# Second layer of a two-layer block: heads taken in pairs, scores on two row strips, f32 value products on two column halves

**Profile.** The page is one execution under the profiler, slowest core; times in us unless marked ns, Lnnn a source line. Parts: engine busy times, 40 slices in busy tenths (PEclk is TensorE's granted clock), DMA queues, the critical chain, the costliest instruction groups (busy, mean ns, idle before and its releaser), DMA issues.

```text
span 520.4 us, 7583 instructions; the slowest of 8 cores (499.5 to 520.4 us)
## 1 busy us (share of the span) xinstructions
PE 432.8 (83%) x3019; PEld 309.3 (59%) x3019; DVE 302.9 (58%) x519; ACT 231.7 (45%) x414; POOL 189.3 (36%) x124
## 2 busy tenths in 40 slices
PE   3797799999996744478882879998999899999986
PEld 2576566666671201037582558886877678777875
DVE  3373874355136666847835266665666666775653
ACT  0350132345433104016520346765778776655563
POOL 6691000000001100106985991395000895697000
PEclk9987555578888565668995699999999999999999
DMA  7014300000052000000000000000000000000000
GB/s 204 26 49 116 79 1 1 1 2 3 2 182 62 1 0 0 0 1 1 1 0 2 0 0 2 1 0 1 0 3 1 0 1 0 2 1 0 1 1 21
DMA packets 6130, 10.02 MB, mean 19 GB/s; under 512 B 1296, under 2 KB 4432, under 8 KB 5712
## 3 DMA queue, kind: packets, MB, share of 16 engines
q1 hardware_dynamic: 5520, 8.34, 5.9%
q10 hardware_dynamic: 576, 1.20, 0.8%
HBM read 6.13 MB, written 0.26 MB: 12 GB/s over the span
## 4 chain that ended last, share of the span: by engine, by line
PE 56%; DVE 18%; POOL 12%; ACT 7%; issue 5%; DMA 1%; POOLq 0%; DVEq 0%; ACTq 0%
PE pair L1224 48%; PE pair L1569 4%; POOL fp_w L599 3%; DVE probs L1063 2%; POOL fp_y L597 2%; DMA xs<-x 1%; ACT probs L758 1%; DVE red L1069 1%; POOL st L485 1%; DVE tmp L876 1%; PE pair L1339 1%; POOL fp_z L593 1%; ACT L758 1%; PE pair L1579 1%; POOL fp_z L591 1%
## 5 line engine op out<-in xcount | busy, mean ns | idle before, releaser
L1166 DVE TENSOR_TENSOR pt_lo<-pair,pt_hi 128x512 fp32r<-128x512 f32 x80 | 53.8, 689 | 41.1 <-ACT pt_hi L766 41.1
L766 ACT ACTIVATE pt_hi<-pair 128x512 fp32r<-128x512 f32 x80 | 46.1, 597 | 50.7 <-PE pair L1569 50.7
L1149 DVE TENSOR_REDUCE nm<-pair 128x1 f32<-128x1024 f32 (+1 forms) x64 | 52.3, 817 | 12.1 <-PE pair L1224 12.1
L758 ACT ACTIVATE probs<-pair,nm 128x1024 f32<-128x1024 f32 (+1 forms) x64 | 50.7, 793 | 8.5 <-DVE nm L1149 8.4
L1224 PE MATMUL pair<-pt_hi,vhl 128*128 128x256 f32 (+2 forms) x128 | 49.6, 404 | 2.6 <-DVE pt_lo L1166 2.6
L1224 PE MATMUL pair<-x_hi,y_hi 128*128 128x512 f32 x96 | 41.6, 433 | 9.9 <-DVE y_lo L1143 5.4
L687 ACT ACTIVATE probs<-pair 128x1024 f32<-128x1024 f32 x28 | 28.7, 1025 | 46.7 <-PE pair L1224 46.7
L534 POOL TENSOR_TENSOR x<-work,cst 128x512 f32<-128x512 f32 x3 | 3.1, 1040 | 125.6 <-PE pair L1224 125.6
L1569 PE MATMUL pair<-cst,probs 128*128 128x128 f32 x320 | 45.4, 272 | 0.9 <-DVE hh L1186 0.9
L599 POOL TENSOR_SCALAR fp_w<-fp_a 128x704 f32<-128x704 f32 (+2 forms) x20 | 43.2, 2162 | 1.8
L583 POOL TENSOR_TENSOR fp_a<-fp_a,qsc 128x704 f32<-128x704 f32 (+2 forms) x4 | 5.9, 1487 | 96.6 <-DVE qsc L900 55.0
(11 more groups left out here) (268 smaller groups left out, 992.5 us busy)
## 6 DMA issues: line engine op xcount, KB each, us to landing
wts<-wtab SPq DMA_DIRECT2D x1, 1216.0 KB, 13.5
hw<-head_w SPq DMA_DIRECT2D x1, 1024.0 KB, 4.9
wo<-wo_t SPq DMA_DIRECT2D x2, 512.0 KB, 8.9
qst<-q_hi SPq DMA_DIRECT2D x8, 96.0 KB, 2.3
kst<-k_hi SPq DMA_DIRECT2D x8, 96.0 KB, 2.3
cst<-ctab ACTq DMA_DIRECT2D x1, 523.0 KB, 10.5
xs<-x SPq DMA_DIRECT2D x1, 512.0 KB, 7.4
wv<-wv_t SPq DMA_DIRECT2D x1, 512.0 KB, 6.0
```

The lines of the kernel that those rows point to most:

```text
L758: act.activation(pb[i % 2][:, P_AT[j]:P_AT[j] + WIDTH[j]], scores_of(j), ACT.Exp, bias=nm1[:, i % 2, j:j + 1], accum_out=dn1[:, i % 2, j:j ...
L766: act.activation(pt_hi[n % NPT][:, P:5 * P], t_bank(p, g), ACT.Copy).then_inc(t_hi, 1)
L1149: dve.tensor_reduce(nm1[:, i % 2, j:j + 1], scores_of(j), X, ALU.max, negate=True).then_inc(s_max, 1)
L1166: dve.tensor_tensor(pt_lo[n % NPT][:, P:5 * P], t_bank(p, g), pt_hi[n % NPT][:, P:5 * P], ALU.subtract).then_inc(t_lo, 1)
```

**Timings so far.**

| | us |
|---|---|
| time, median of 3 runs | 523.24 (519.83 to 523.75) |
| the profiled execution, span of the slowest core (core 6) | 520.4 |
| the other cores' spans | 499.5 to 512.1 |
| PE busy on core 6 | 432.8 (83%) |
| DVE, ACT, POOL busy on core 6 | 302.9, 231.7, 189.3 |
| second layer's loop on core 6, first score to last store issued | 292.7 to 517.7 |

**Reference program.**

```python
    xn = _layernorm(x, axis=-1)
    s = _L1_attn_ref(xn, wq, wk, wv, wo)        # 16 heads of 64, causal softmax over the sequence
    g = _silu(_L1_ffn_ref(xn, w_gate, w_up, w_down))
    x = x + s * g
...
    q, k, v = (proj(wq), proj(wk), proj(wv))
    scores = jnp.einsum('bhqd,bhkd->bhqk', q, k) * scale
    scores = jnp.where(causal, scores, -jnp.inf)
    probs = jax.nn.softmax(scores, axis=-1)
    out = jnp.einsum('bhqk,bhkd->bhqd', probs, v)
    return jnp.einsum('bse,he->bsh', out.transpose(0, 2, 1, 3).reshape(B, S, -1), wo)
...
    gate = fp4_linear(x, w_gate)                # x and w rounded in blocks of 16 to a 4-bit grid
    y = fp4_linear(x, w_up)
    h = jax.nn.silu(gate) * y
    return fp4_linear(h, w_down)
```

**Modification.** Heads are taken in pairs: `for i in range(NPAIR + 1)` with 8 pairs. The pair is heads i and i + 8, one on SBUF partitions 0 to 63 and one on 64 to 127.

- Keys and queries are now projected (`project_k`, twice 512 columns; `project_q`, once), f32, for both heads in one matmul, and each is split in a hi part by ACT and a lo part by DVE. `G`, `x_hi`, `x_lo`, `proj_y` go.
- `scores(i, n)`: the same three products, each 64 rows deep; the two heads' matmuls alternate, on rows 0 to 63 and 64 to 127, into different banks.
- Value products are plain f32 on the transposed probabilities, 64 columns wide; the two heads' matmuls alternate between output partitions 0 to 63 and 64 to 127 of `bank(6)`. `pt_hi`, `pt_lo`, `vhl` go.
- So each transposed bank has one eviction: ACT those of head 0, DVE those of head 1. Same for the values of a pair (one bank each).
- Banks 4, 5 and 7 are one ring (`BANKS1`): every projection, transpose bank, row-sum bank, output and feed-forward result takes the next bank in a fixed queue and waits until the bank's last user is drained (`take`).
- The output is projected in two rounds of four pairs (`project_out(0)` in iteration 5, `project_out(1)` at the very end), from `oT`, instead of after every head.
- Silu is computed as x * (1 + tanh(x/2)) / 2: `Tanh` on ACT, two combined multiplies on DVE.
- The feed-forward jobs move: w0 at pair 1; w1, w2, xqT, g0, u0, g1, u1 at 2; g2, u2, g3, u3 at 3; hqT and down in the last iteration. `fp4_parts` are at 1, 3 and 5.

The diff, cut to its core (new waits, queue and order are shown whole on PE; on ACT and DVE only what is computed differently):

```diff
-X_AT = {1: "w0", 2: "w1", 3: "w2", 4: "xqT", 5: "gu0", 6: "gu1", 7: "gu2", 8: "gu3", 13: "hqT0", 14: "hqT1", 15: "hqT2"}
-X_JOBS = list(X_AT.values()) + ["down"]
+X_AT = {1: ("w0",), 2: ("w1", "w2", "xqT", "g0", "u0", "g1", "u1"), 3: ("g2", "u2", "g3", "u3"),
+        NPAIR: ("hqT0", "hqT1", "hqT2", "down")}
+GO = 4
...
+def queue_of_banks():
+    out = [("k", 0, 0), ("k", 0, 1), ("q", 0)]
+    for i in range(NPAIR + 1):
+        if i:
+            out += [("T", i - 1, u) for u in range(6)]
+        if i == GO + 1:
+            out.append(("o", 0))
+        if i:
+            out += [("T", i - 1, u) for u in range(6, 8)]
+        if i + 1 < NPAIR:
+            out += [("k", i + 1, 0), ("k", i + 1, 1)]
+        if i:
+            out += [("T", i - 1, 8), ("T", i - 1, 9)]
+        if i + 1 < NPAIR:
+            out.append(("q", i + 1))
+        if i:
+            out.append(("r", i - 1))
+        if i < NPAIR:
+            out += [("v", i, 0), ("v", i, 1)]
+        out += [("x", name) for name in X_AT.get(i, ())]
+    out.append(("o", 1))
+    return out
+BANKS1 = queue_of_banks()
...
+        def bank1(key):
+            return bank((4, 5, 7)[BANK1_AT[key] % 3])
...
-                    act.activation(pt_hi[n % NPT][:, P:5 * P], t_bank(p, g), ACT.Copy).then_inc(t_hi, 1)
...
+                    act.activation(pt[0][n % NPT][:, :], bank1(key), ACT.Copy).then_inc(bank_by_a, 1)
...
-                        act.activation(sg[:, int(name[2]) % 2, :], bank(4)[:, 0:FI], ACT.Silu).then_inc(x_by_a, 1)
...
+                        act.activation(sg[:, t % 2, :], m[:, 0:FI], ACT.Tanh, scale=0.5).then_inc(ffn_tanh, 1)
...
+                    dve.tensor_copy(pt[1][n % NPT][:, :], bank1(key)).then_inc(bank_by_v, 1)
...
+                        link(dve.scalar_tensor_tensor(hh[:, t, :], sg[:, t % 2, :], 1.0, bank1(key)[:, 0:FI],
+                                                      ALU.add, ALU.mult))
...
+                        dve.scalar_tensor_tensor(hh[:, t, :], hh[:, t, :], 0.5, bank1(key)[:, 0:FI],
+                                                 ALU.mult, ALU.mult).then_inc(h_ready, 1)
...
+                def take(key):
+                    k = BANK1_AT[key]
+                    if k >= 3:
+                        bank_taken(pe, BANKS1[k - 3])
+                    return bank1(key)
+                def project_k(i, a):
+                    mm(take(("k", i, a)), wkT[:, i, :], xnT[:, a * 512:(a + 1) * 512]).then_inc(filled1, 1)
+                def project_q(i):
+                    mm(take(("q", i)), wqT[:, i, :], xqT[:, :]).then_inc(filled1, 1)
+                def project_v(i, a):
+                    m = take(("v", i, a))
+                    w = wv[:, :].rearrange("p (h k e) -> p k h e", h=2, e=E1)[:, i, :, :]
+                    for t in range(4):
+                        ins = mm(m[:, t * P:(t + 1) * P].rearrange("p (h e) -> p h e", h=2),
+                                 xnT[:, (4 * a + t) * P:(4 * a + t + 1) * P], w)
+                    ins.then_inc(filled1, 1)
...
                 def scores(i, n):
                     j = SLOTS[n]
                     if n == 0:
-                        pe.wait_ge(y_lo_ready, i + 1)
+                        bank_taken(pe, ("q", i))
                         if i:
-                            pe.wait_ge(s_exp, i * TQ)
-                    if n == 1 and i:
-                        pe.wait_ge(v_lo, min(4 + i, 16))
-                    if n >= 2:
-                        pe.wait_ge(s_exp, i * TQ + 1)
+                            pe.wait_ge(s_exp, i * TQ * 2)
+                    else:
+                        pe.wait_ge(s_exp, (i * TQ + min(n, 2)) * 2)
                     w = WIDTH[j]
-                    S = scores_of(j)
+                    kh, kl, qh, ql = (s[i % 2] for s in (k_h, k_l, q_h, q_l))
                     y = slice(j * P, (j + 1) * P)
                     for at in range(0, w, 512):
                         to = min(w, at + 512)
-                        mm(S[:, at:to], y_hi[:, y], x_hi[:, at:to], stop=False)
-                        mm(S[:, at:to], y_hi[:, y], x_lo[:, at:to], start=False, stop=False)
-                        mm(S[:, at:to], y_lo[:, y], x_hi[:, at:to], start=False)
-                    mm(S[:, w - 2 * P:w], ident_b[:, :], causal_b[:, :], start=False, skip_group_check=True)\
-                        .then_inc(s_full, 1)
+                        for part, (qq, kk) in enumerate(((qh, kh), (qh, kl), (ql, kh))):
+                            for h in range(2):
+                                rows = slice(E1 * h, E1 * h + E1)
+                                mm(scores_of(h, n)[:, at:to], qq[rows, y], kk[rows, at:to], start=(part == 0),
+                                   stop=(part == 2))
+                    for h in range(2):
+                        mm(scores_of(h, n)[:, w - 2 * P:w], ident_b[:, :], causal_b[:, :], start=False,
+                           skip_group_check=True).then_inc(s_full, 1)
...
+                def transposes(p, u):
+                    g, h = u // 2, u % 2
+                    m = take(("T", p, u))
+                    pe.wait_ge(s_exp, (p * TQ + TQ - 1 - min(j for _, j in GROUPS[g])) * 2 + h + 1)
                     at = 0
                     for kb, j0 in GROUPS[g]:
                         for j in range(j0, TQ):
...
+                            ins = pe.transpose(m[:, at:at + P], pb[p % 2][h][:, P_AT[j] + kb * P:P_AT[j] + (kb + 1) * P],
+                                               ident)
                             at += P
...
+                    ins.then_inc(filled1, 1)
...
                 def pv(p, g):
                     n = p * NG + g
-                    pe.wait_ge(t_lo, n + 1)
-                    if g == 0 and p:
-                        pe.wait_ge(o_ready, p)
-                    if g == 0 and p == 0:
-                        pe.wait_ge(zeroed, 2 * NPT)
-                    if g == 0 and p % VH == 0:
-                        pe.wait_ge(v_lo, p + 4)
-                    at = P
+                    for h in range(2):
+                        bank_taken(pe, ("T", p, 2 * g + h))
+                    if g == 0:
+                        for a in range(2):
+                            bank_taken(pe, ("v", p, a))
+                        if p:
+                            pe.wait_ge(o_ready, p)
+                    at = 0
                     for k, (kb, j0) in enumerate(GROUPS[g]):
                         to = at + (TQ - j0) * P
-                        wide_at, j1 = (at - P, j0 - 1) if j0 == 3 else (at, j0)
-                        for part in (pt_hi, pt_lo):
-                            ins = mm(bank(6)[:, j1 * P:TQ * P], vhl[p // VH % 2][:, kb, p % VH, :],
-                                     part[n % NPT][:, wide_at:to], start=(g == 0 and k == 0 and part is pt_hi),
-                                     skip_group_check=True)
+                        for h in range(2):
+                            ins = mm(bank(6)[E1 * h:E1 * h + E1, j0 * P:TQ * P], vp[p % 2][:, kb, E1 * h:E1 * h + E1],
+                                     pt[h][n % NPT][:, at:to], start=(g == 0 and k == 0), skip_group_check=True)
                         at = to
                     ins.then_inc(pv_done, 1)
...
+                def project_out(go):
+                    m = take(("o", go))
+                    for p in range(GO * go, GO * go + GO):
+                        pe.wait_ge(o_ready, p + 1)
+                        for t in range(TQ):
+                            ins = mm(m[:, t * C:(t + 1) * C], oT[:, p % GO, t * P:(t + 1) * P], wo[:, p, :],
+                                     start=(p == GO * go and t == 0), skip_group_check=True)
...
+                for i in range(NPAIR + 1):
                     p = i - 1
...
+                    if i < NPAIR:
                         scores(i, 0)
...
+                    if i:
+                        for u in range(3):
+                            transposes(p, u)
+                        pv(p, 0)
+                        transposes(p, 3)
+                        transposes(p, 4)
+                        pv(p, 1)
+                        transposes(p, 5)
+                    if i == GO + 1:
+                        project_out(0)
+                    if i < NPAIR:
+                        scores(i, 1)
+                    if i:
+                        transposes(p, 6)
+                        pv(p, 2)
+                        transposes(p, 7)
+                    if i + 1 < NPAIR:
+                        project_k(i + 1, 0)
+                        project_k(i + 1, 1)
+                    if i:
+                        transposes(p, 8)
+                        transposes(p, 9)
+                    if i < NPAIR:
+                        scores(i, 2)
+                        scores(i, 3)
+                    if i:
+                        pv(p, 3)
+                        pv(p, 4)
+                    if i + 1 < NPAIR:
+                        project_q(i + 1)
+                    if i:
```

(7 more changed lines are left out.)

571 lines of the change are left out of this document (278 added, 293 removed).

**Predicted.** PE's column count was taken as the bound. Start 294.5, pair 0 15.7, pairs 1 to 7 158.5 and tail 21.5 sum to 490.2, 27.5 less than 517.7; off the 523.2 median, forecast 496, range 485 to 521.

**After the run.** The edit saved 3.4% of the run time.

The changed kernel takes 503.4 us (median of 4 runs, 497.7 to 505.7) against 521.6 us for the kernel before (4 runs beside it, 519.8 to 523.8). The ratio is 0.966, with a 95% interval of 0.956 to 0.976. The forecast was 496; the gain is 18 us where 27.5 were forecast.

What follows compares the result with a forecast made beforehand.

Steps and rivals of the forecast that it cites:

- The bound: Second layer: PE's streamed columns set a head's time; other work matters only where it makes PE wait.
- Overlap of strips and halves: Scores and values of a pair: two heads run nearly fully side by side, 18.7 us a pair against 26.4 in series.
- Evictions, maxima, exps: Per pair: DVE sums to 13.4 us and ACT to 12.9, both under PE's 18.7, so neither is the bound.
- The steady pair, 21.0 us: Attention pair in the second layer: 20.4 us worked out, some 2 of it waits, plus 0.6; 10.5 a head.
- 0.1 at each of nine strip blocks and 0.6 on top: Loss allowed in each pair for imperfect overlap: 0.1 us per strip block inside the schedule, 0.6 us a pair added.
- Pairs 1 to 5: Loop iterations, most with added feed-forward, scales or output projection work: 22.1, 26.0, 23.8, 21.0 and 24.5 us.
- Tanh: Gates: two table loads go, 1.1 us each in four heads; the added DVE multiply is covered by scores.
- Start, tail, POOL, clock: Second layer: first scores at 294.5, tail 21.5 us against 14.1, POOL's rounding hidden with about 20 us of room, full clock.
- the forecast's sign: Sign to look for in the profile after: clock 1.0 through the second layer.
- the forecast case: Whole kernel: nearly full overlap holds, 496 us, spanning 485 to 506; chance 0.60.
- the case on the ring and the two chains: Three shared banks and chains through ACT and DVE cost 1.5 to 2 us a pair more, 508 to 512; chance 0.12.
- in-series cases: Strips or halves do not overlap: one of them, 516 us, chance 0.10; neither overlaps, 537 us, chance 0.08.

Runs made afterwards that it cites:

- e6: Changed kernel with the two heads' value products kept apart by full-array transposes: 234.6 us from first maximum to last step on six cores, against 203.9.
- e8: Changed kernel with VectorE's four-bit scales moved from ahead of the first maximum to behind a transposed bank's copy: 202.6 us from first maximum to last step, against 203.9.
- e3: Changed kernel with the causal masks of slots 2 and 3 written before their score strips: 201.2 us from first maximum to last step, against 203.9.

**Why the prediction was right or wrong.**

**The bound.** Right. PE's order of work set the time and still does; removing waits and changes of form, nearly all by PE's order (VectorE's scales and the last copies moved too), gave 15.4 us more (203.9 to 188.4).

**Overlap of strips and halves.** Right, and shown: score records of the two heads in twos, a value group of four passes a head in 1.02 us (0.95 forecast), and 31 us lost when either is kept from overlapping. The forecast rested on first-layer rows with four strips or quarters and with two strips of 32 rows, and those carried over to two strips of 64 rows and two halves with f32 data. TensorE: Matmul & The Clock Gate (part 3) of the Trainium skill, by whose rule two halves that share row groups would have their weight loads exposed, did not decide the time here: eight products on two halves take as long as four on one (e6).

**Evictions, maxima, exps.** Right: neither engine became the bound. VectorE's busy time is 277.8 us (302.9 before) and ScalarE's 192.6 (231.7).

**The steady pair, 21.0 us.** This is the step that failed, in size. Its terms were about 2 of waits, 0.1 at each of nine strip blocks and 0.6 on top, and so 17.5 of streaming. A quiet pair took 22.35 (e8). Pair 6 of the changed kernel, 22.7, has 17.8 of streaming, 2.4 of waits (0.3 of them from VectorE's scales), and 2.5 for the rest where 1.5 was allowed. So some 1.0 us of the excess is this last term, and 0.3 or so each stand in streaming and waits. The mis-sized term is a price for each change of the array's form, and a block in strips or halves has two, one of them often paid by the full-array work beside it (transposes, masks, keys); the forecast counted one loss for each block (nine, where groups 3 and 4 are in fact one and the pair has eight). e3 measured it alone: 0.14 us a change, 16 in a pair. TensorEngine Tiling (Array Packing) of the Trainium skill has, among its key properties, that a change of tiling mode drains the engine; the traces agree in that time is lost at each change, 0.10 us out of the strips and 0.20 into them. The sum was 10.1 us short: 8.7 in pairs 1 to 7, 0.7 in pair 0 and 0.8 in the tail. The 8.7 spread unevenly, since the forecast had allowed 22.0 for pair 6 and its 19.1 for pair 7 had room.

**Pairs 1 to 5.** Longer than forecast by 1.1 to 2.4 us each. Besides the above, pair 4 has VectorE's scales ahead of its first maximum, which the forecast's 21.0 for it left out. e8 prices them: 1.0 us in pair 4, most of it only displaced.

**Tanh.** The sum had 4.4 us for it. Alone in the kernel before it is 5.4; within pairs, 1.5. The sizes of the stages contained it, so it didn't make the sum wrong, but as a reason it was a larger part of the gain than the text let it be.

**Start, tail, POOL, clock.** The first scores were forecast at 294.5 and came at 294.7. That is in part luck, since the second layer's first maximum starts up to 12 us earlier on the other cores. The tail was 22.3 where 21.5 was forecast, with a wait of 0.90 for the last copy of the hidden rows. POOL's last step is over at 471.4, 6.8 us ahead of the last iteration. The granted clock is 1.00 from 320 us on, but it was not 1.0 through the whole second layer, as the forecast's sign had it. In pair 0, after a stretch in which PE was busy for 1.01 of 3.30 us, it fell to 1.2 GHz, on this core and in the same place on the other seven:

```profile
301.30:304.70 3.40, 3.40 (x12) 1.55 (x8) 1.82 (x2) 1.55 (x3) 3.31 (x2) 0.50 0.00 0
```

How much of pair 0's 0.7 us comes from this was not tested.

**The rivals.** The outcome, 503.4, lies in the upper part of the forecast case (485 to 506). PE waited for copies in the ring before T9, v1 and group 0, as the sign of the case on the ring and the two chains (508 to 512) said, but about 2 us of those waits had been counted, and the larger part of the excess was in changes of form. Neither of the in-series cases occurred.

**What to carry to other kernels.**

When small matmuls are packed in strips or halves, count the changes between packed and full-array work and price each (some 0.15 us here, 16 in a pair), not only the columns saved; then look for the waits and the changes of form that another order takes away. Order alone gave 9.1 us here, nearly all of it waits, masks ahead of their strips 2.7 by three changes less a pair, and all such edits together 15.4, where the change itself gave 12.5 to 16.4 beside tanh. Before crediting a gain to one of two edits made together, run each alone: tanh was worth 5.4 us by single heads and 1.5 within pairs. And compare kernels over the stretch that the edit touches when the rest of the program varies by more than the effect.
